# The ones and zeros beside the values come ahead of three quarters of the second pair's gathers

## The chip, the cores and the metric

The kernel runs on one core of one Trainium2 chip. The metric is the device time of one execution in microseconds (us), and the time of a kernel is the median of its runs. A TensorE matmul is written PE, its weight load PEld, VectorE is DVE, ScalarE is ACT, GpSimd is POOL, and SyncE, which here only issues DMAs, is SP.

## The reference, cut to what matters

Two layers are added to a state `x` of 4 sequences of 512 tokens of width 128. Each of them is an attention and a feed-forward part side by side.

```python
xn = layernorm(x)
x = x + linear_attention0(xn)          # causal, 16 heads of 8, gated
      + moe(xn)                        # 8 experts, top 2 of 8 by a router, FF = 512
xn = layernorm(x)
x = x + linear_attention1(xn)          # exp features, not causal, 16 heads of 8
      + local_transformer(xn)          # 2 layers: window-64 attention, 8 heads of 64, then gated FFN
```

The `local_transformer` takes `xn` of the second norm through `qkv`, a norm and a rotation of q and k, scores over a band of 64 keys, softmax, values, output projection, and a feed-forward part, twice.

## The kernel before, in words

The four sequences are handled as two pairs (`U = 2`): the first pair is b = 0, 1, the second b = 2, 3. Each sequence has `T = 4` tiles of 128 tokens. An order written out by hand, `make_plan`, gives each of the five engines its own list of stages; every engine walks its list in order and waits on semaphores. `put(name, ...)` appends a stage to all lists; an engine that has no work for a stage skips it.

The mixture of experts sorts tokens into 128-row tiles with indirect DMAs (`scatter`) into DRAM, runs the tiles (`moe_T`, `moe_H`, `moe_Y`), and SP stores each result tile to DRAM (`out_rows`). `gather(b, c)` on POOL (line 821) fetches, for sequence b and choice c (first or second expert), four tiles of 128 rows with four indirect DMAs. So the second pair needs 2 x 2 x 4 = 16 of them. `gather(2, 0)` first waits until all stores of the pair's tiles have landed. `combine(b)` on DVE (line 1334) waits for the eight gathers of b and adds the rows to x.

Behind the experts comes the second layer. Its local transformer is a pipeline of steps over 32 tiles (16 per inner layer); in step s each engine works on tile s, s-1, and so on, in the order of `STEPS`, with other stages put beside it as "early", "mid" and "late". Of the first steps these matter:

- The stage `layers` has work only on POOL: it waits until PE has projected all four sequences of the first layer (`proj_done`, B = 4), then sets a column of ones beside the values in `v_tiles` (line 886) and zeros `vb` (line 887) for each of the two sequences in flight, and raises `v_marked` twice.
- `project_qk` (PE, line 1706), `raw` (ACT, line 935), `squares` (ACT, line 942), `rotate1` (DVE, line 1351), `sums` (DVE, lines 1367 and 1369), `rotate2` (POOL, line 834), `rotate` (DVE, line 1360), `inverse_norms` (POOL, line 840), `scale` (POOL, line 847) and `transpose_qk` (PE, the helper of line 1529) bring q and k of a tile to the scores.
- `project_v` (PE, line 1712) and `values` (ACT, line 952): the value tile is copied from PSUM beside the ones. For the first tile `values` waits for `v_marked` too.
- Late in steps 0 and 1 stand the stages of the first pair's second linear attention: `l1_start` (POOL, line 893), `l1_qkv` for sequence 0 and 1 (PE, lines 1843 and 1846; ACT, line 1049; DVE, line 1450), `l1_feat` (PE, lines 1854 to 1859; ACT, line 1054), `l1_kv` (PE, line 1868; DVE, line 1454), `l1_num` (PE, line 1876; DVE, lines 1462 to 1469). After these come `combine(2)` and the norm of sequence 2 on DVE.

ACT's list in step 0 is raw, squares, values, then the copies of `l1_qkv`. PE's is project_qk, project_v, `l1_qkv(0)`, `l1_qkv(1)`, `l1_feat(0)`, and in step 1 project_qk, project_v, transpose_qk of tile 0, `l1_feat(1)`, `l1_kv`, `l1_num`. POOL's is rotate2 of tile 0, the two copies of `l1_start`, inverse_norms and scale of tile 0, rotate2 of tile 1. DVE's is rotate1 and sums of tile 0, the two value sums of `l1_qkv`, then rotate of tile 0, rotate1 and sums of tile 1, `l1_kv`, `l1_num`, combine(2). The second `l1_qkv` on PE writes PSUM banks that ACT must have read for the first.

Of the kernel before, what the change touches and what calls it, by code (L numbers as in the profile page):

```python
# [16 lines left out]
U = 2  # L17
# [103 lines left out]
def make_plan():  # L121
# [3 lines left out]
    def put(name, *rest, on=tuple(STEPS)):  # L125
        for engine in on:
            plan[engine].append((name,) + rest)

    def experts(k):

        for _ in range(k):
            s = at[0]
            if s <= SLOT_TILES + 1:
                if s == 0:
                    for j in range(MOE_SLOTS - 2):
                        put("moe_load", j)
                    for j in range(MOE_SLOTS - 1):
                        put("moe_rows", j)
                for name, j in (("moe_rows", s + MOE_SLOTS - 1), ("moe_load", s + MOE_SLOTS - 2), ("moe_T", s), ("moe_H", s - 1), ("moe_Y", s - 2)):
                    if 0 <= j < SLOT_TILES:  # L140
                        put(name, j)
                at[0] += 1
# [58 lines left out]
    first, second = range(U), range(U, B)  # L201
# [53 lines left out]
        experts(1)  # L255
    items(1, beside_second)
    experts(SLOT_TILES + 2 - at[0])
    for b in second:
        put("gather", b, 0)
        put("gather", b, 1)  # L260
    for name in ("att_T", "project0"):
        for b in second:
            put(name, b)
    put("layers", 0)

    beside = {}

# [59 lines left out]
def build(nc, A, out):  # L327
    with ExitStack() as ctx:
# [361 lines left out]
        def uses(j):  # L690

            return j // MOE_SLOTS + 1

        plan = make_plan()
        hidden_at = {stage[1:]: k for k, stage in enumerate(stage for stage in plan["PE"] if stage[0] == "hidden")}
        assert sorted((l, b) for b, l, j in hidden_at) == [(l, b) for l in range(L) for b in range(B) for j in range(3)]
# [1303 lines left out]
```

How the kernel before makes its waits and increments, by code:

```python
        def load(sp):  # L589
# [7 lines left out]
            for dst, src in ((cst[:], A["cst"]), (colv[:], A["colv"])):  # L597
                sp.dma_start(dst, src).then_inc(consts_loaded, 16)
            load_x(1)
            first = [(rW[:], A["L0_ffn_router_W"]), (rows[:], A["rows"].partition_broadcast(P)),
                     (w0[:, 0:384], A["L0_attn_w_qkv"]), (w0[:, 384:512], A["L0_attn_w_gate"]), (band_raw, A["band"])]
            for dst, src in first:
                sp.dma_start(dst, src).then_inc(first_loaded, 16)
            load_x(2)
            load_x(3)
            sp.wait_ge(zeros_set, 1)
            for rows_of in slot_rows:
                sp.dma_start(rows_of.rearrange("(j p) d -> p j d", p=P), bc(zero_row, 1, PAIR_TILES)).then_inc(zeros_stored, 16)
            for dst, src in ((wproj[:], A["L0_attn_w_proj"]), (b2ext[0:E, :], A["L0_ffn_b2"]),
# [17 lines left out]
        def make_consts(dve):  # L628
            dve.wait_ge(consts_loaded, N_CONSTS)
            nc.vector.tensor_copy(identb[:], ident)
            dve.wait_ge(first_loaded, N_FIRST)
            nc.vector.tensor_copy(bandb[:].rearrange("p i k -> p (i k)"), band_raw).then_inc(consts_made, 1)
# [1 line left out]
        def make_tables(dve):  # L635
            dve.wait_ge(small_loaded, 16 * 3)
            for l in range(L):
                for c in range(2):
                    for q in range(2):
# [86 lines left out]
                def values_before(b, l, t):  # L727
                    sp.wait_ge(v1_ready, tile_number(b, l, t) + 1)
                    if tile_number(b, l, t) >= U:
```

## Time and profile before

| | |
|---|---|
| time, median of 3 runs | 693.53 us (692.77 to 694.32) |
| profiled execution, its own time | 697.47 us |
| span of the trace | 695.7 us |
| mean granted TensorE clock | 0.956 of full speed |
| busy: PE, PEld | 595.3 us (86%), 449.7 us (65%) |
| busy: DVE, ACT, POOL | 461.4 us (66%), 380.9 us (55%), 376.3 us (54%) |
| DMA | 53.62 MB, mean 77 GB/s |

The span runs from the first to the last instruction of the trace; the time of the profiled execution has 1.8 us more around it. All positions below are in us from the start of the span. The stages of this change lie between 238 and 285 us.

### The profile page before, as it was taken

What the parts mean: (1) busy time and instruction counts of PE and PEld (TensorE: products, weight loads), DVE (VectorE), ACT (ScalarE), POOL (GpSimd) and SP (SyncE); (2) the same over time, 40 slices, a digit from 0 to 9 for tenths busy, and PEclk for the clock granted to TensorE, in tenths of its full rate; (3) what the DMA queues carried; (4) which work ended last, traced back from release to release, by engine and by line L of the source; (5) the groups of instructions that cost most, each with busy time, mean ns of one, the idle gap of its engine ahead of it and who ended that gap; (6) DMA issues with size and microseconds to landing.
All of it is one profiled execution on the core that took longest, in us unless ns stands there. A gap on an engine that the chain in (4) does not pass through costs nothing.

```text
span 695.7 us, 13707 instructions
## 1 busy us (share of the span) xinstructions
PE 595.3 (86%) x5096; PEld 449.7 (65%) x5096; DVE 461.4 (66%) x930; ACT 380.9 (55%) x690; POOL 376.3 (54%) x248
## 2 busy tenths in 40 slices
PE   3557888986988847669999999999999999998876
PEld 3355778876977724546776766666657667576754
DVE  5876673371597223786898895688965889764263
ACT  4236645368545416336777674766656667646331
POOL 4482235004771285446999784589745898633010
PEclk9978999999999968888999999999999999999999
DMA  9934468576784110000110110100100111001001
GB/s 278 311 111 142 115 187 231 141 198 181 189 252 115 58 49 16 1 15 17 32 33 17 32 29 5 25 19 22 33 16 16 25 24 27 22 13 51 1 1 31
DMA packets 41148, 53.62 MB, mean 77 GB/s; under 512 B 5061, under 2 KB 29434, under 8 KB 41082
## 3 DMA queue, kind: packets, MB, share of 16 engines
q1 hardware_dynamic: 39034, 48.54, 25.0%
q0 software_dynamic: 2048, 4.20, 2.0%
q8 instruction: 42, 0.69, 0.4%
q14 instruction: 24, 0.20, 0.1%
HBM read 36.09 MB, written 9.18 MB: 65 GB/s over the span
## 4 chain that ended last, share of the span: by engine, by line
PE 58%; DVE 16%; issue 9%; POOL 8%; ACT 7%; DMA 2%; SPq 0%; DVEq 0%; POOLq 0%; ACTq 0%
PE ps L1529 10%; PE ps L1706 6%; PE ps L1682 4%; PE ps L1674 4%; PE ps L1746 4%; PE ps L1794 3%; PE ps L1951 3%; PE ps L1938 3%; PE ps L1939 3%; PE ps L1774 3%; PE ps L1624 3%; PE ps L1712 3%; POOL slot_rows L810 2%; POOL arena L821 2%; DVE arena L1126 2%
## 5 line engine op out<-in xcount | busy, mean ns | idle before, releaser
L1529 PE MATMUL ps<-cst,arena 128*128 128x128 f32 x782 | 121.0, 286 | 44.6 <-DVE arena L1213 10.4
L1529 PEld LDWEIGHTS ps<-cst,arena 128*128 128x128 f32 x782 | 92.0, 146 | 74.9 <-issue 33.4
L840 POOL TENSOR_TENSOR rn<-ssq,cst 128x16 f32<-128x16 f32 x32 | 92.8, 2901 | 42.9 <-DVE ssq L1369 41.5
L847 POOL TENSOR_TENSOR arena<-arena,rn 128x1024 f32<-128x1024 f32 x32 | 72.2, 2256 | 44.9 <-DVE arena L1360 42.4
L834 POOL TENSOR_TENSOR arena<-arena,tabs 128x512 f32<-128x512 f32 x64 | 88.2, 1400 | 4.8 <-ACT arena L935 4.8
L800 POOL TENSOR_TENSOR arena<-arena 128x1152 f32<-128x1152 f32 x14 | 30.4, 2194 | 78.9 <-DVE arena L1213 50.6
L1351 DVE TENSOR_TENSOR arena<-arena,tabs 128x1024 f32<-128x1024 f32 x32 | 45.2, 1411 | 32.4 <-ACT arena L935 32.3
L1706 PE MATMUL ps<-wqkv,arena 128*128 128x512 f32 x128 | 62.7, 614 | 3.5 <-ACT arena L923 2.6
L935 ACT ACTIVATE arena<-ps 128x1024 f32<-128x1024 f32 x32 | 32.8, 1025 | 54.8 <-PE ps L1706 54.8
L1005 ACT ACTIVATE arena<-ps,arena 128x128 f32<-128x128 f32 x184 | 52.4, 369 | 13.1 <-PE ps L1674 12.7
L1682 PE MATMUL ps<-arena 128*128 128x128 f32 x368 | 52.9, 290 | 3.2 <-ACT arena L1011 3.1
L1674 PE MATMUL ps<-arena 128*128 128x128 f32 x368 | 52.2, 288 | 1.6 <-DVE slot L1325 0.9
L965 ACT ACTIVATE arena<-arena 128x1024 f32<-128x1024 f32 x32 | 33.9, 1058 | 33.2 <-DVE arena L1379 33.2
L1682 PEld LDWEIGHTS ps<-arena 128*128 128x128 f32 x368 | 48.4, 205 | 4.3 <-ACT arena L1005 3.9
L1674 PEld LDWEIGHTS ps<-arena 128*128 128x128 f32 x368 | 47.7, 202 | 4.5 <-ACT arena L999 1.2
L780 POOL TENSOR_TENSOR rstd<-ve,cst 128x4 f32<-128x4 f32 (+1 forms) x16 | 21.7, 1381 | 49.6 <-DVE ve L1121 49.5
L1245 DVE TENSOR_TENSOR arena<-ps,arena 128x576 f32<-128x576 f32 x32 | 24.2, 755 | 35.7 <-PE ps L1624 35.7
L810 POOL DMA_INDIRECT slot_rows<-arena,slot x32 | 33.2, 1036 | 27.0 <-DVE slot L1325 17.9
L1375 DVE TENSOR_REDUCE mx<-ps 128x8 f32<-128x1024 f32 x32 | 39.1, 1222 | 12.6 <-PE ps L1746 11.4
L1774 PEld LDWEIGHTS ps<-arena 128*64 128x64 f32 x1024 | 32.5, 137 | 22.9 <-issue 22.9
L821 POOL DMA_INDIRECT arena<-out_rows,slot x32 | 30.9, 965 | 23.7 <-DMA out_rows<-arena 14.6
L999 ACT ACTIVATE arena<-ps,arena 128x128 f32<-128x128 f32 x46 | 21.0, 456 | 41.4 <-PE ps L1529 31.9
(191 smaller groups left out, 1296.9 us busy)
## 6 DMA issues: line engine op xcount, KB each, us to landing
arena<-in_pack SPq DMA_DIRECT2D x46, 515.0 KB, 3.9
arena<-arena SPq DMA_DIRECT2D x56, 130.0 KB, 2.2
slot_rows<-arena SPq DMA_DIRECT2D x2, 1472.0 KB, 11.8
arena<-slot_rows SPq DMA_DIRECT2D x46, 64.0 KB
out_rows<-arena SPq DMA_DIRECT2D x46, 64.0 KB, 3.5
wqkv<-in_L_ffn_wqkv SPq DMA_DIRECT2D x1, 1536.0 KB
x<-in_x SPq DMA_DIRECT2D x4, 256.0 KB, 4.8
out<-x SPq DMA_DIRECT2D x4, 256.0 KB, 2.5
```

The costliest lines, as they stand in the source:

```text
L810: g.indirect_dma_start(slot_rows[p][:], bass.IndirectOffsetOnAxis(ap=slot[:, i, n:n + 1], axis=0), tiles(xhat, n // T, n % T), None).then_ ...
L821: g.indirect_dma_start(got[:, b % 2, (c * T + t) * P:(c * T + t + 1) * P], None, out_rows[b // U][:], bass.IndirectOffsetOnAxis(ap=slot[:, ...
L834: last = g.tensor_tensor(o[:, :, :, a:a + HD], q[:, :, :, c:c + HD], bc(tabs[:, l, 1, t, :, a:a + HD], 2, H1), ALU.mult)
L840: g.tensor_tensor(rn[:, b % 2], ssq[:, b % 2], mhalf, ALU.pow).then_inc(rn_ready, 1)
L847: g.tensor_tensor(qk, qk, bc(rn[:, b % 2], 2, D1), ALU.mult).then_inc(rotated, 1)
L1005: last = a.activation(cols(hidT[:, i % 2], c), cols(ps[:, h_bank(i)], c), ACT.Gelu, bias=pack_parts(i)[3][:, c:c + 1])
L1351: step(v.tensor_tensor(front["t1"][:, s].rearrange("p (q h d) -> p q h d", q=2, h=H1), front["qn"][:, s].rearrange("p (q h d) -> p q h d", ...
L1529: return nc.tensor.transpose(dst, src, ident)
L1674: last = mm(cols(ps[:, h_bank(j)], c), cols(pack_parts(j)[0], c), xsT[:, j % 2], start=True, stop=True)
L1682: last = mm(ps[:, Y_BANK, 0:P], cols(hidT[:, j % 2], c), cols(pack_parts(j)[1], c), start=(c == 0), stop=(c == FC - 1))
L1706: last = mm(ps[:, QK[c], :], tiles(hT, b, t), wqkv[:, l, c * 512:(c + 1) * 512], start=True, stop=True)
L1774: last = mm(ps[w * W:(w + 1) * W, OB[i], j * DV:(j + 1) * DV], probsT[:, b % 2, at:at + W], vals, start=True, stop=True)
```

## The change

The stage `layers` and the 16 gathers of the second pair change places in part. Four gathers (sequence 2, first choice) stay where they were. The stage `layers` follows them, and the other twelve gathers come behind it. Only POOL has work for these two kinds of stage, so only POOL's list changes; `att_T` and `project0` have no work on POOL. What each stage does and what it waits for stays the same.

```diff
     items(1, beside_second)
     experts(SLOT_TILES + 2 - at[0])
-    for b in second:
-        put("gather", b, 0)
-        put("gather", b, 1)
+    put("gather", U, 0)
     for name in ("att_T", "project0"):
         for b in second:
             put(name, b)
     put("layers", 0)
+    put("gather", U, 1)
+    for c in range(2):
+        put("gather", U + 1, c)
```

## Rows read from the trace of the kernel before

**Rows 1.** The page: busy time, share of the span and instructions of each engine.

```profile
PE 595.3 (86%) x5096; PEld 449.7 (65%) x5096; DVE 461.4 (66%) x930; ACT 380.9 (55%) x690; POOL 376.3 (54%) x248
```

**Rows 2.** Waits, 232 to 300 us: waiter <- awaited: total us, times, longest.

```profile
DVE arena L1450 <- PE ps L1846: 14.0, 2, 12.8
...
PE ps L1843 <- ACT arena L1049: 9.0, 1, 9.0
ACT arena L952 <- POOL arena L887: 8.5, 1, 8.5
```

**Rows 3.** Timeline of POOL: start, duration, line, operation, [idle before <- releaser].

```profile
238.34 1.04 POOL L821 DMA_INDIRECT arena<-out_rows,slot  x1 [14.56 <-DMA out_rows<-arena]
...
242.19 0.94 POOL L821 DMA_INDIRECT arena<-out_rows,slot  x1 [0.30 <-issue]
243.44 0.95 POOL L821 DMA_INDIRECT arena<-out_rows,slot  x1 [0.30 <-issue]
...
250.93 1.31 POOL L821 DMA_INDIRECT arena<-out_rows,slot  x1 [0.30 <-issue]
...
258.48 0.17 POOL L886 MEMSET arena<- 128x8 f32 x2
...
259.59 2.48 POOL L834 TENSOR_TENSOR arena<-arena,tabs 128x512 f32<-128x512 f32 x2
...
262.30 2.93 POOL L840 TENSOR_TENSOR rn<-ssq,cst 128x16 f32<-128x16 f32 x1
269.39 1.90 POOL L847 TENSOR_TENSOR arena<-arena,rn 128x1024 f32<-128x1024 f32 x1 [4.16 <-DVE arena L1360]
...
290.36 2.81 POOL L847 TENSOR_TENSOR arena<-arena,rn 128x1024 f32<-128x1024 f32 x1 [9.19 <-DVE arena L1360]
```

**Rows 4.** Timeline of ACT, 250 to 261 us.

```profile
250.13 1.06 ACT L942 ACTIVATE arena<-arena 128x1024 f32<-128x1024 f32 x1
259.74 0.60 ACT L952 ACTIVATE arena<-ps 128x512 f32<-128x512 f32 x1 [8.55 <-POOL arena L887]
260.23 2.42 ACT L1049 ACTIVATE arena<-ps,bl 128x512 f32<-128x512 f32 x4
```

**Rows 5.** Timeline of PE, 243 to 288 us.

```profile
243.63 0.79 PE L1661 MATMUL ps<-b2ext,arena 9*128 9x128 f32 x2
...
251.12 1.88 PE L1843 MATMUL ps<-arena,wl 128*128 128x512 f32 x4
252.84 1.05 PE L1846 MATMUL ps<-wl,arena 128*128 128x128 f32 x8
262.90 3.65 PE L1843 MATMUL ps<-arena,wl 128*128 128x512 f32 x4 [9.02 <-ACT arena L1049]
...
268.01 1.10 PE L1854 MATMUL ps<-arena,Rblk 128*128 128x512 f32 x2 [0.56 <-ACT arena L1049]
...
271.58 1.88 PE L1706 MATMUL ps<-wqkv,arena 128*128 128x512 f32 x4
...
275.54 1.04 PE L1529 MATMUL ps<-cst,arena 128*128 128x128 f32 x8
...
286.68 1.12 PE L1712 MATMUL ps<-wqkv,arena 128*128 128x512 f32 x2
```

**Rows 6.** Timeline of DVE, 268 to 288 us.

```profile
268.10 1.22 DVE L1360 TENSOR_TENSOR arena<-arena 128x1024 f32<-128x1024 f32 x1
...
285.31 2.31 DVE L1334 SCALAR_TENSOR_TENSOR x<-arena,wts,x 128x128 f32<-128x128 f32 x8
```

**Rows 7.** Windows: busy PE, PEld, DVE, ACT, POOL; granted clock, DMA share, GB/s.

```profile
256.00:257.00 1.00, 0.00 (x0) 0.00 (x0) 0.00 (x0) 0.00 (x0) 0.71 (x1) 0.54 0.23 66
...
266.00:267.00 1.00, 1.00 (x7) 0.60 (x6) 0.00 (x0) 0.66 (x2) 0.00 (x0) 0.84 0.00 0
...
290.00:291.00 1.00, 0.00 (x0) 0.00 (x0) 1.00 (x2) 0.00 (x0) 0.64 (x1) 0.61 0.00 0
...
275.50:284.00 8.50, 8.03 (x55) 6.62 (x54) 3.60 (x8) 2.88 (x6) 5.55 (x3) 1.00 0.07 16
```

## The prediction

> **What bounds the kernel now.** The page first: PE is busy for 86% of the span, so a spell in which it stands idle early in the second layer is a candidate for lost time [rows 1]. I then read the waits from 232 to 300 us, where POOL's gathers and the stage `layers` lie, and looked for one long wait that others repeat. There are three, and they are one chain. ACT's copy of the first value tile waits 8.5 us for POOL's zeros on line 887; PE's second `l1_qkv` waits 9.0 us for ACT's line 1049, which stands behind that copy in ACT's list; DVE's second value sum waits 12.8 us for PE's line 1846 [rows 2]. The timelines show what is at the head of it. POOL issues 16 gathers from 238.34 to 258.48 us, one each 1.25 us, then its memsets, and starts rotate2 at 259.59 [rows 3]. ACT ended squares at 251.19 and copies the values only at 259.74, with 8.55 us of idle time put down to POOL [rows 4]. PE stands still for 9.02 us until 262.90 [rows 5]. DVE does rotate of tile 0 only at 268.10, right behind the late value sum [rows 6], and POOL, which had ended the inverse norms at 262.30 + 2.93 = 265.23, waits another 4.16 us for that rotate and scales at 269.39 [rows 3]. PE transposes tile 0 at 275.54 [rows 5]. From there on each engine's list is walked without a wait for the gathers.
>
> **The change part by part.** POOL's four first gathers are untouched: the fourth ends at 242.19 + 0.94 = 243.13. What is new is that POOL then stands at the wait of `layers` for PE's last projection. That one ends at 243.63 + 0.79 = 244.42 [rows 5], which does not depend on POOL. So POOL, which did not wait there, waits 1.3 us, and the 12 other gathers are queued behind it. The memsets took 259.59 - 258.48 = 1.11 us [rows 3]; I take the start at 244.5 and the end at 245.6.
>
> ACT: the copy of the values then waits for the later of `v_marked` (245.6), squares (251.19 [rows 4]) and PE's first project_v (which ended before line 1843 could run far, about 251.3 us [rows 5]). So it starts at 251.35 instead of 259.74 and the 8.4 us are gone from ACT. Its two copies and squares for `l1_qkv(0)` follow in some 2.4 us [rows 4], perhaps 0.3 more because PE is just delivering the banks (251.12 + 1.88 = 253.00): they end at 254.6. SP's DMA of the first value tile goes out earlier too; it has nothing behind it before step 1, cost nothing.
>
> PE: the second `l1_qkv` starts at 254.9 instead of 262.90, 8.0 us earlier. Line 1843 took 3.65 us there at the lower clock, and 1.88 at 251.12 [rows 5]. From its start to that of `l1_feat(0)` it was 268.01 - 262.90 = 5.11 us; with the clock up it is 1.7 less for the four matmuls and as much as ACT allows, about 3.7. So `l1_feat(0)` stands at 258.6, project_qk of tile 1 (3.57 us later, 271.58 - 268.01) at 262.2, and project_v ends at 262.2 + (275.54 - 271.58) = 266.1, by the same rows. PE would be ready for the transposes of tile 0 at 266.1, that is 9.4 us earlier. Were this all that counts, the gain would be 9.4. It is not, and here lies the step that sets the sum.
>
> POOL: the twelve gathers took 258.48 - 243.44 = 15.04 us [rows 3]. They now start at 245.6 + 0.3 = 245.9 and end at 260.95. Rotate2 starts at 260.95 instead of 259.59, 1.36 us later: the new wait is paid here. With the two copies behind it, it takes 262.30 - 259.59 = 2.71, of which rotate2 itself is 2.41; the inverse norms take 2.93 [rows 3]. That gives 263.4 for rotate2's end, 263.66 and 266.6. DVE's rotate needs only rotate2 now, since its value sum is done by 258.3: it runs from 263.4 to 264.6 beside the inverse norms. So POOL no longer waits for it, and scales at 266.6. That operation took 1.90 us with DVE at rest and 2.81 with DVE busy [rows 3]; here DVE does rotate1 and sums of tile 1, so I take the middle, end at 269.0, with 268.5 and 269.4 as ends. PE's transposes start at 269.1 instead of 275.54: **6.4 us earlier** (5.9 to 6.9). What is late next is therefore POOL's own chain, 3.0 us behind PE.
>
> The clock: PE now stands idle from 266.1 to 269.1, after a pause of about 1 us at the wait for raw of tile 1. In the trace before, the granted clock fell during idle spells: in the spell from 252.84 + 1.05 = 253.9 [rows 5], where the window from 256 has a mean of 0.54, so the fall came near 256.1, 2.2 us after its begin; and in the one from 286.68 + 1.12 = 287.8, where the window from 290 has 0.61, so near 290.2, 2.4 us after it [rows 5, 7]. At the restart of 262.90 it was 1.2 GHz and rose to 2.4 near 266.3 (mean of 0.84 from 266), 3.4 us later [rows 7]: four matmuls cost 3.65 instead of 1.88 us, 1.8 more [rows 5]. The stretch from 275.5 to 284 ran at full clock [rows 7]. Now I expect the fall in or at the end of the new idle spell, and the restart at the transposes and `l1_feat(1)` at 1.2 GHz for about that 3.4 us. This work is on the path (transposes, `l1_feat(1)`, `l1_kv`, then DVE, then combine), so it costs **1.7 us** (0 to 2.4). The earlier restart at 262.90 paid the same price, but by the sum above that price vanishes in PE's slack against POOL. The Trainium skill (TensorE: Matmul & The Clock Gate, What's actually happening) says that the low clock is the default state and that activity releases it; by that rule a restart after an idle spell is slow whoever caused it, which is what these rows show, and it takes 1.7 of the 6.4 back.
>
> The Trainium skill (SBUF — State Buffer, the warning on DVE and DMAs from GpSimd) also says that GpSimd is locked out while DVE runs an operation in a two-port mode and cannot write descriptors. It speaks against moving gathers beside DVE work. The row at 250.93 us shows a size for it: a gather of 1.31 us beside DVE's rotate1 and sums, others 0.94 [rows 3]. The DVE work beside the gathers is the same after the change, save the second value sum of 0.69 us, which would touch one more gather: 0.4 us, inside the range.
>
> Combine: combine(2) stands at 285.31 before [rows 6] and some 5 us earlier after. Its last gather is now the eighth, issued by about 251; combine(3) needs the sixteenth, issued at 260.95, and comes after combine(2). Both are hidden by 20 us or more.
>
> Sum: -6.4 + 1.7 = -4.7 us. All later steps are copies of the old ones at an earlier time; nothing in them waits for something that did not shift. The profiled execution would take 697.47 - 4.7 = 692.8 us, its span 691.0. It lies 3.9 us above the median of the runs, as a level and not at a place that the change touches, so I subtract from the median: 693.53 - 4.7 = **688.8 us**.
>
> **The rivals.**
> A, the clock stays up. PE's new idle spell is 3.0 us, little more than the 2.2 to 2.4 us after which it fell before. If it does not fall ahead of the dense stretch, the gain is the full 6.4 us: 687.1. Against it: two thin spells stand in a row. By the skill's rule above it would need activity shortly before, which `l1_feat(0)` and project_qk give. Chance 0.22.
> B, POOL's chain grows. DVE's work now lies beside POOL's at new places: rotate beside the inverse norms, sums beside scale. If each of rotate2, inverse norms and scale takes 0.9 us more (2.81 - 1.90 [rows 3]) and three gathers 0.37, the transposes stand 3 to 4 us later, and with the slow restart the gain is about 1: 692.5. Chance 0.07.
> C, slower. The clock stays at 1.2 GHz from the restart at 269 to the end of `l1_num`, because the PE stretches there are cut by waits for DVE and ACT. That stretch is 275.5 to 284 in the trace before, with 8.0 us of PE work at full clock [rows 7]; at half clock it costs 8.0 more, against a gain of 6.4: +1.6, 695.1 us. It decides from the point where over 6.4 us of full-clock work is done at 1.2 GHz. [...] Against: the same stretch kept the full clock before, and a slow restart lasted 3.4 us. Chance 0.04.
> D, the release is another: ACT's wait is put down to the last semaphore, and could end with PE's project_v. The row puts ACT's start 0.1 us behind line 887 and 8.5 us behind project_v, so this is nearly excluded, as is that the gain is lost later by a wait on something fixed in time. 693.5, chance 0.04.
>
> **How the numbers follow.** My case, one slow restart, has 0.63; its own range is 687.5 to 690.3 (scale's bounds, 1.2 to 2.4 for the clock, and the 0.8 us that runs differ by). A to D have 0.22, 0.07, 0.04, 0.04. The range 686.2 to 691.0 takes in my case and most of A, and leaves out B, C, D and the tail of A. A measurement of this kernel can tell some 0.2% (1.4 us) from no change. Faster by more than that: 0.63 + 0.22 + a part of B and of D = 0.91. Within it: the rest of B and D, 0.05. Slower: C, 0.04.
>
> **What would show it.** Right: ACT's line 952 first at 251 to 252 us; PE's second line 1843 near 255; POOL's first memset at 244.5 with a wait for PE's line 1661; rotate2 near 261; POOL's line 847 first near 266.6 with no wait for DVE; PE's first transposes of tile 0 near 269 with an idle 3 us put down to POOL's line 847; granted clock 0.5 for some 3 us after about 269. Wrong: transposes before 267 (POOL is not the bound), or after 271 (B), or a combine(2) less than 4 us earlier than 285.31, or a combine(2) well earlier and an end that is not.

## The result, and the profile after

The changed kernel takes 690.08 us (median of 20 runs, 684.39 to 694.77), the kernel before beside it 693.30 us (20 runs, 691.25 to 697.58). The ratio is 0.9941, 95% interval 0.9919 to 0.9962: about 4.1 us faster (2.6 to 5.6); the two medians alone lie 3.2 us apart. One run of the changed kernel, of 694.77 us, counts as slow and is not in the ratio. Two more sets gave 0.9953 (0.9923 to 0.9983) and 0.9946 (0.9933 to 0.9960). The profiled execution took 688.34 us with a span of 686.5.

Lines of the changed kernel stand one higher than before (line 821 is now 822). The two profiled executions differ by 9.1 us, but not all of that is the change. PE's last projection of the first layer ends at 236.62 + 0.79 = 237.41 after, and at 244.42 before [rows 5]: 7.0 us earlier, though PE's list up to there is the same and waits for nothing that the change moves. So I count from that end. Two intervals carry the argument: **A**, to PE's transposes of tile 0, and **B**, to combine(2) on DVE. Before: A = 275.54 - 244.42 = 31.1, B = 285.31 - 244.42 = 40.9 [rows 5, 6].

POOL's timeline of the changed kernel; it answers to [rows 3]:

```profile
235.40 0.94 POOL L822 DMA_INDIRECT arena<-out_rows,slot  x1 [0.30 <-issue]
237.48 0.15 POOL L887 MEMSET arena<- 128x8 f32 x2 [1.14 <-PE ps L1662]
...
238.09 0.53 POOL L888 MEMSET arena<- 128x520 f32 x1
238.78 0.95 POOL L822 DMA_INDIRECT arena<-out_rows,slot  x1
...
253.04 0.94 POOL L822 DMA_INDIRECT arena<-out_rows,slot  x1 [0.30 <-issue]
254.00 2.50 POOL L835 TENSOR_TENSOR arena<-arena,tabs 128x512 f32<-128x512 f32 x2
256.44 1.37 POOL L894 COPY arena<-cst 128x16 f32<-128x16 f32 x2
257.77 2.93 POOL L841 TENSOR_TENSOR rn<-ssq,cst 128x16 f32<-128x16 f32 x1
260.85 1.90 POOL L848 TENSOR_TENSOR arena<-arena,rn 128x1024 f32<-128x1024 f32 x1
```

The new wait is there: POOL stands 1.14 us for PE's line 1662 with twelve gathers behind it. The old one is gone: line 848 has no wait for DVE, where it had 4.16 us. Rotate2 starts 254.00 - 237.41 = 16.6 us behind the last projection, against 259.59 - 244.42 = 15.2 before.

ACT and PE of the changed kernel, for [rows 4] and [rows 5]:

```profile
243.13 1.06 ACT L943 ACTIVATE arena<-arena 128x1024 f32<-128x1024 f32 x1
244.31 0.60 ACT L953 ACTIVATE arena<-ps 128x512 f32<-128x512 f32 x1
245.25 2.42 ACT L1050 ACTIVATE arena<-ps,bl 128x512 f32<-128x512 f32 x4 [0.34 <-PE ps L1844]
```
```profile
247.93 1.95 PE L1844 MATMUL ps<-arena,wl 128*128 128x512 f32 x4 [1.05 <-DVE arena L1451]
...
258.20 1.12 PE L1713 MATMUL ps<-wqkv,arena 128*128 128x512 f32 x2 [1.11 <-ACT arena L936]
262.80 1.66 PE L1530 MATMUL ps<-cst,arena 128*128 128x128 f32 x8 [3.47 <-POOL arena L848]
264.25 1.92 PE L1855 MATMUL ps<-arena,Rblk 128*128 128x512 f32 x2
265.96 1.34 PE L1856 MATMUL ps<-arena,cst 128*128 128x512 f32 x2
267.14 0.38 PE L1859 MATMUL ps<-Rblk,arena 128*128 128x128 f32 x2
```

ACT's wait of 8.55 us is gone, PE's of 9.02 us has shrunk to 1.05 (now for DVE's value sum). In their place stands one wait of 3.47 us for POOL's line 848. So A is 262.80 - 237.41 = 25.4: 5.7 us shorter. Behind it line 1855 takes 1.92 us, twice its usual 1.02. The windows show why, by the last number but two, the granted clock:

```profile
262.00:263.00 1.00, 0.20 (x2) 0.20 (x3) 0.00 (x0) 0.00 (x0) 1.00 (x2) 1.00 0.00 0
263.00:264.00 1.00, 1.00 (x7) 1.00 (x7) 0.00 (x0) 0.35 (x1) 1.00 (x2) 0.59 0.00 0
...
265.00:266.00 1.00, 1.00 (x3) 0.38 (x2) 0.00 (x0) 0.10 (x1) 1.00 (x2) 0.50 0.00 0
266.00:267.00 1.00, 1.00 (x3) 0.49 (x2) 0.00 (x0) 0.00 (x0) 1.00 (x1) 0.70 0.00 0
```

By these means the clock fell near 263.2, 0.4 us after PE had started again behind its idle spell, and rose near 266.6.

Combine(2) comes at 274.32, so B is 36.9: 4.0 us shorter. B - A has grown from 9.8 to 11.5.

```profile
274.32 2.30 DVE L1335 SCALAR_TENSOR_TENSOR x<-arena,wts,x 128x128 f32<-128x128 f32 x8
```

### The profile page after: what moved, and what is told of

Same layout as the page of the kernel before. It is cut to its first block, busy times and chain, and to the rows that moved or that the text cites. A ratio compares the mean times of both kernels' runs of the same rounds, so it can differ in the third digit from the quotient of the medians.

```text
span 686.5 us, 13707 instructions
## 1 busy us (share of the span) xinstructions
PE 592.7 (86%) x5096; PEld 447.0 (65%) x5096; DVE 460.4 (67%) x930; ACT 380.6 (55%) x690; POOL 375.3 (55%) x248
## 4 chain that ended last, share of the span: by engine, by line
PE 60%; DVE 17%; issue 8%; ACT 7%; POOL 6%; DMA 1%; SPq 1%; DVEq 0%; ACTq 0%; POOLq 0%
PE ps L1530 10%; PE ps L1707 6%; PE ps L1675 4%; PE ps L1747 4%; PE ps L1683 4%; PE ps L1795 3%; PE ps L1952 3%; PE ps L1939 3%; PE ps L1940 3%; PE ps L1625 3%; PE ps L1775 3%; PE ps L1713 2%; DVE arena L1127 2%; POOL arena L822 2%; DVE mx L1376 2%
## 5 line engine op out<-in xcount | busy, mean ns | idle before, releaser
L801 POOL TENSOR_TENSOR arena<-arena 128x1152 f32<-128x1152 f32 x14 | 30.4, 2192 | 73.2 <-DVE arena L1214 49.0
L1683 PE MATMUL ps<-arena 128*128 128x128 f32 x368 | 51.2, 284 | 3.3 <-ACT arena L1012 3.2
L1675 PE MATMUL ps<-arena 128*128 128x128 f32 x368 | 50.5, 281 | 1.8 <-ACT arena L913 0.9
L1683 PEld LDWEIGHTS ps<-arena 128*128 128x128 f32 x368 | 46.7, 199 | 4.2 <-ACT arena L1006 4.0
L1675 PEld LDWEIGHTS ps<-arena 128*128 128x128 f32 x368 | 46.1, 196 | 5.0 <-issue 1.4
L781 POOL TENSOR_TENSOR rstd<-ve,cst 128x4 f32<-128x4 f32 (+1 forms) x16 | 21.7, 1378 | 49.5 <-DVE ve L1122 49.4
L1775 PEld LDWEIGHTS ps<-arena 128*64 128x64 f32 x1024 | 32.5, 137 | 22.9 <-issue 22.9
L1000 ACT ACTIVATE arena<-ps,arena 128x128 f32<-128x128 f32 x46 | 21.0, 456 | 41.9 <-PE ps L1530 32.4
L822 POOL DMA_INDIRECT arena<-out_rows,slot x32 | 31.0, 970 | 23.6 <-DMA out_rows<-arena 14.6
```

Of the source, the lines that this page charges most:

```text
L822: g.indirect_dma_start(got[:, b % 2, (c * T + t) * P:(c * T + t + 1) * P], None, out_rows[b // U][:], bass.IndirectOffsetOnAxis(ap=slot[:, ...
L1675: last = mm(cols(ps[:, h_bank(j)], c), cols(pack_parts(j)[0], c), xsT[:, j % 2], start=True, stop=True)
L1683: last = mm(ps[:, Y_BANK, 0:P], cols(hidT[:, j % 2], c), cols(pack_parts(j)[1], c), start=(c == 0), stop=(c == FC - 1))
L1775: last = mm(ps[w * W:(w + 1) * W, OB[i], j * DV:(j + 1) * DV], probsT[:, b % 2, at:at + W], vals, start=True, stop=True)
```

## The experiments

All were timed beside the kernel before on the same chip, and each profile gives A and B. Medians in us; the experiments stand in three sets on three chips (e1 to e4, e5 to e8, e9 to e11), so the ratio is the number to compare. A and B are of one execution each.

| kernel | median | ratio to before (95%) | A | B | idle of PE ahead of A's end |
|---|---|---|---|---|---|
| before (its profile) | 693.3 | 1 | 31.1 | 40.9 | none |
| changed | 690.1 | 0.9941 (0.9919 to 0.9962) | 25.4 | 36.9 | 3.5 |
| e1, changed again | 691.4 | 0.9953 (0.9923 to 0.9983) | 25.4 | 36.9 | 3.5 |
| e2, ones after 8 gathers | 687.0 | 0.9898 (0.9866 to 0.9929) | 24.2 | 35.7 | 2.2 |
| e3, after 12 | 687.6 | 0.9915 (0.9885 to 0.9945) | 26.2 | 36.0 | none |
| e4, after 0 | 696.2 | 1.0052 (1.0031 to 1.0073) | 31.4 | 43.9 | 7.7 |
| e5, changed, idle spell filled | 686.9 | 0.9910 (0.9885 to 0.9935) | 26.5 | 36.3 | none |
| e6, 16 gathers, ones on DVE | 687.4 | 0.9912 (0.9889 to 0.9935) | 23.6 | 33.3 | none |
| e7, eight gathers late | 687.1 | 0.9900 (0.9881 to 0.9918) | 23.6 | 33.3 | none |
| e8, twelve late | 689.6 | 0.9947 (0.9929 to 0.9965) | 23.6 | 33.3 | none |
| e9, e7 with short waits filled | 684.9 | 0.9875 (0.9852 to 0.9898) | 21.7 | 31.4 | none |
| e10, e7 again | 686.3 | 0.9882 (0.9857 to 0.9906) | 23.6 | 33.3 | none |
| e11, changed, third time | 690.2 | 0.9946 (0.9933 to 0.9960) | 25.2 | 36.3 | 3.5 |

**The changed kernel again.** No edit.

> The changed kernel once more, beside the others of this set. Two intervals are read in each profile, both from the end of PE's last projection of the first layer (line 1661 of the kernel before). A: to PE's transposes of tile 0. B: to combine(2) on DVE. Before: A 31.1, B 40.9 us. My theory (POOL's chain sets A, and the idle spell of PE ahead of it costs a slow restart) expects A 25.4 and B 36.9 again, a gain of about 4 us against the kernel before. The theory that only the release of ACT counts expects a gain of 8 us, which the first profile does not have. If the clock plays no part, B - A must be 9.8 as before; with a slow restart it is 11.5.

A 25.4 and B 36.9, to 0.02 us the same intervals, although the last projection ended at 239.86 instead of 237.41. So the two intervals can be compared between profiles better than the spans can. e11 below shows that they too can differ: its B is 0.6 us shorter.

**Where the ones stand among the gathers: e2, e3, e4.** The stage `layers` moves behind 8, 12 or 0 of the 16 gathers. For e2, against the changed kernel:

```diff
     put("gather", U, 0)
+    put("gather", U, 1)
     for name in ("att_T", "project0"):
         for b in second:
             put(name, b)
     put("layers", 0)
-    put("gather", U, 1)
     for c in range(2):
         put("gather", U + 1, c)
```

> The ones and zeros come behind 8 gathers, not 4. POOL then does not wait for PE's last projection, and v_marked comes 4.9 us behind it, still before ACT wants it (6.9 us). My theory: POOL's chain starts 1.4 us earlier than with 4 gathers, A 24.0; B 35.5 with a slow restart of PE, 33.8 if the shorter idle spell of 2 us keeps the clock: 1.4 to 3 us faster than the changed kernel. The theory that the release of ACT alone sets the gain: ACT starts at the same time as in the changed kernel, so A and B as there, no difference.

Measured as expected for POOL's chain: ACT is released no earlier than in the changed kernel, since it did not wait for POOL there either, and A falls by 1.2 us all the same. POOL and PE of e2:

```profile
244.97 0.17 POOL L887 MEMSET arena<- 128x8 f32 x2
...
263.50 1.90 POOL L848 TENSOR_TENSOR arena<-arena,rn 128x1024 f32<-128x1024 f32 x1
```
```profile
265.46 1.09 PE L1530 MATMUL ps<-cst,arena 128*128 128x128 f32 x8 [2.24 <-POOL arena L848]
266.38 1.79 PE L1855 MATMUL ps<-arena,Rblk 128*128 128x512 f32 x2
```

The memset carries no wait any more. PE still waits 2.24 us for line 848, and the slow restart is still there (1.79 us in place of 1.02): an idle spell of 2.2 us is enough for it, in this profile. The whole gain in the medians is not in these intervals, though: e2 is 1.2 us ahead of the changed kernel in A and B and only 0.2 us at the fourth scale (74.3 us behind the last projection against 74.4 and 74.5), while the medians of the same set lie 4.5 us apart, with intervals that just overlap.

e3, against the changed kernel:

```diff
     put("gather", U, 0)
+    put("gather", U, 1)
+    put("gather", U + 1, 0)
...
     put("layers", 0)
-    put("gather", U, 1)
-    for c in range(2):
-        put("gather", U + 1, c)
+    put("gather", U + 1, 1)
```

> The ones and zeros come behind 12 gathers. v_marked comes 9.9 us behind the last projection, so ACT copies the values 3 us later than in the changed kernel, and PE is ready for the transposes of tile 0 3 us later, at about 25.0; POOL's chain would be ready at 24.0. My theory: A 25.0, PE hardly idle before it, clock kept, B 34.8: 2 us faster than the changed kernel although ACT is released 3 us later. The theory of ACT's release alone: 3 us slower than the changed kernel. If the clock plays no part: A 25.0, B 34.8 against 35.2 in the changed kernel, equal within the noise.

Here ACT is held again, by 3.56 us:

```profile
250.35 0.60 ACT L953 ACTIVATE arena<-ps 128x512 f32<-128x512 f32 x1 [3.56 <-POOL arena L888]
```

A is 26.2, later than in the changed kernel and 1.2 later than I expected, because ACT is released 3.4 us later and not 3.0, and because PE's idle spell now lies ahead of the second `l1_qkv` with the slow restart behind it: from that stage to `l1_feat(0)` it takes 5.2 us in place of 3.7. But B is 36.0, 0.9 shorter than in the changed kernel: nothing slow is left between the two. Releasing ACT 3 us later did no harm (687.6 us against 691.4 for the changed kernel in the same set, with intervals that overlap), where the theory of ACT's release alone expects 3 us more.

e4, against the changed kernel:

```diff
-    put("gather", U, 0)
...
     put("layers", 0)
+    put("gather", U, 0)
     put("gather", U, 1)
```

> The ones and zeros come ahead of all 16 gathers. POOL waits for PE's last projection with all gathers behind it. My theory: POOL's chain is 5.0 us later than in the changed kernel: A 30.4; PE idle for 8 us, slow restart, B 41.9: 1 us slower than the kernel before. The theory of ACT's release alone: the same as the changed kernel, 4 us faster than before.

All gathers behind POOL's wait for PE make the kernel slower than before, by 0.5%. POOL and PE of e4:

```profile
237.55 0.15 POOL L887 MEMSET arena<- 128x8 f32 x2 [21.62 <-PE ps L1662]
...
266.90 1.90 POOL L848 TENSOR_TENSOR arena<-arena,rn 128x1024 f32<-128x1024 f32 x1
```
```profile
268.86 1.97 PE L1530 MATMUL ps<-cst,arena 128*128 128x128 f32 x8 [7.66 <-POOL arena L848]
```

POOL waits 21.6 us for PE, then PE 7.7 us for POOL. ACT copies the values 7.85 us behind the last projection, against 15.3 in the kernel before, so its early release alone does not make the kernel faster. A is 31.4 as against 30.4 expected (the inverse norms took 3.92 us instead of 2.93, with DVE's rotate1 beside them), B 43.9 against 41.9: B - A is 12.5, with both the transposes and `l1_feat(1)` slow.

**The idle spell filled: e5.** Behind the matmul of `project_v` in the changed kernel:

```diff
+                    if tile_number(b, l, t) == 1:
+                        for _ in range(3):
+                            mm(ps[:, SCORE[0], :], tiles(hT, b, t), wqkv[:, l, 1024:1536], start=True, stop=True)
```

> The changed kernel, with three matmuls of 512 columns more on PE behind the project_v of tile 1, into a PSUM bank that the scores overwrite later; nothing reads what they write. They fill 2.6 us of the idle spell of 3.5 us ahead of the transposes of tile 0. My theory (the idle spell costs a slow restart): A 25.4 as in the changed kernel, B - A 9.8 in place of 11.5, B 35.2, so 1.7 us faster although PE does more work. If the 1.7 us have another cause (DVE or ACT beside it), B stays at 36.9.

B - A is 9.8 in place of 11.5, as expected: 1.75 us of PE's work less in the same stretch. It is the idle spell that slows it. A is 26.5 and not 25.4, because in this profile the clock stayed low for the first 10 us, PE came to the filler 2.2 us late (22.97 against 20.79 us behind the last projection for the project_v ahead of it), and scale took 2.48 us; the filler then ran 0.6 us past the end of scale. So only 0.6 us is left in B. By the ratios e5 is 2.1 to 3.0 us faster than the changed kernel in its three sets; that is more than the 0.6 us in B. At the fourth scale it is 0.3 to 1.2 us ahead, and the rest is open.

**The ones on DVE: e6.** All 16 gathers stay in one row; DVE sets the ones and zeros behind its last addition of the first layer, with the same wait for `proj_done` and the same semaphore. POOL's list loses the stage.

```diff
+                    if name == "layers":
+                        dve.wait_ge(proj_done, B)
+                        for u in range(U):
+                            for t in range(2):
+                                v.memset(v_own(u, t).rearrange("p (h d) -> p h d", h=H1)[:, :, D1:DV], 1.0)
+                            v.memset(vb[:, u], 0.0).then_inc(v_marked, 1)
```

> All 16 gathers in one row as in the kernel before, and the ones and zeros set by DVE, which is idle behind the last addition of the first layer. v_marked comes early and POOL waits for nothing. My theory: rotate2 of tile 0 starts 14.1 us behind the last projection (16.6 in the changed kernel), A 22.9, PE idle for 1 us, clock kept, B 32.6: 8 us faster than the kernel before, 4 faster than the changed one. The theory that the early ones alone set the gain: as the changed kernel.

Rotate2 starts 251.01 - 238.17 = 12.8 us behind the last projection (I expected 14.1; the gathers begin 7.02 us ahead of the end of the last projection here and 6.08 in the kernel before, and the one that took 1.31 us there took 1.03), and PE does not wait for POOL any more. A is 23.6 where I expected 22.9, B 33.3 where I expected 32.6. Both are 0.7 late because the bound is now PE, with the low clock in its first 9 us. By the ratio it is 6.1 us faster than the kernel before, where I expected 8.

**Gathers in POOL's hole: e7, e8.** e7, against e2: eight gathers, the ones, and the eight of sequence 3 late in step 1:

```diff
-    for c in range(2):
-        put("gather", U + 1, c)
+    for stage in ((3, 0), (3, 1)):
+        at_step(1, "late", "gather", *stage)
```

> Eight gathers (sequence 2), the ones and zeros, and the eight gathers of sequence 3 in the hole that POOL has in step 1, behind rotate2 of tile 1. My theory: POOL's chain to scale of tile 0 is then ahead of PE, A is PE's own 21.9, no idle spell, B 31.7; 9.2 us faster than the kernel before: about 684.5. POOL's gathers end at 33.3 and its inverse norms at 36.2, just ahead of DVE's rotate of tile 1. C, the interval to the transposes of tile 1: 48.8 before, 44.8 in the changed kernel, 39.6 here.

POOL of e7:

```profile
256.61 1.90 POOL L848 TENSOR_TENSOR arena<-arena,rn 128x1024 f32<-128x1024 f32 x1 [4.58 <-DVE arena L1361]
262.12 3.54 POOL L835 TENSOR_TENSOR arena<-arena,tabs 128x512 f32<-128x512 f32 x2 [3.61 <-ACT arena L936]
265.82 1.06 POOL L822 DMA_INDIRECT arena<-out_rows,slot  x1 [0.15 <-issue]
...
275.78 2.95 POOL L841 TENSOR_TENSOR rn<-ssq,cst 128x16 f32<-128x16 f32 x1
278.87 1.90 POOL L848 TENSOR_TENSOR arena<-arena,rn 128x1024 f32<-128x1024 f32 x1
```

POOL waits for the others again, so it is off the path. PE goes from project_v to the transposes without a pause. A is 23.6, not 21.9: PE's own chain is the bound, and in this profile its clock was low until 9.4 us behind the last projection (the 9.8 in the expectation of e9 is misread), which costs it the 1.7. By the ratio it is 6.9 us faster than the kernel before, where I expected 9.2. e6, which leaves all gathers in one row, has the same A and B and, at the fourth scale, the same 72.0 us, so what the place of the gathers wins here is that POOL is off the path, which e6 reaches as well. The second scale, of tile 1, stands 278.87 - 239.51 = 39.4 us behind the last projection, against 279.36 - 237.41 = 42.0 in the changed kernel, and the transposes of tile 1 (C of the expectation) 41.3, expected 39.6.

e8, against e7:

```diff
-    put("gather", U, 1)
...
-    for stage in ((3, 0), (3, 1)):
+    for stage in ((2, 1), (3, 0), (3, 1)):
         at_step(1, "late", "gather", *stage)
```

> As the one with eight gathers in step 1, but with twelve of them there: all but the first four. A and B as there (21.9 and 31.7), since combine(2) needs only four of the twelve. But POOL's gathers now end at 38.4 and its inverse norms of tile 1 at 41.3, later than DVE's rotate: C 44.4 in place of 39.6, 4.8 us slower than with eight: about 689.5. If the place of the gathers behind scale counted alone, the two would be equal.

A and B are those of e7, but the inverse norms of tile 1 come late:

```profile
279.28 0.94 POOL L821 DMA_INDIRECT arena<-out_rows,slot  x1 [0.30 <-issue]
280.25 2.94 POOL L840 TENSOR_TENSOR rn<-ssq,cst 128x16 f32<-128x16 f32 x1
283.34 1.90 POOL L847 TENSOR_TENSOR arena<-arena,rn 128x1024 f32<-128x1024 f32 x1
```

The second scale stands at 283.34 - 238.62 = 44.7, 5.4 us behind that of e7, and C is 46.7, expected 44.4. The median of the same set is 2.5 us higher than e7's (689.56 against 687.10). The hole holds eight gathers and not twelve. Of the 5.4 us, 1.6 are won back by the fourth scale (3.8 us are left there).

**The short waits filled, and repeats: e9 to e11.** To e7 are added five matmuls of 256 columns in PE's short waits: one ahead of each of the first two project_v, two ahead of the second `l1_qkv`, one ahead of `l1_feat(0)`.

```diff
+                def fill(n):
+                    for _ in range(n):
+                        mm(ps[:, SCORE[0], 0:256], tiles(hT, 0, 0), wqkv[:, 0, 0:256], start=True, stop=True)
```

> The kernel with eight gathers in step 1, with five matmuls of 256 columns more on PE in its short waits between the first project_qk and l1_feat, into a bank that nothing reads. In the profile with eight late gathers the granted clock stayed at 1.2 GHz until 9.8 us behind the last projection and A was 23.6; in those where it rose at 5 us PE's own chain would give 21.9. If the short waits are what keeps the clock down, it rises at about 5 us here and A is 22 to 22.5 (each filler can cost up to 0.4 us at the lower clock): up to 1.5 us faster. If they are not, A is 24 or later and nothing is gained.

> The kernel with eight gathers in step 1 once more. PE has no wait for POOL left, so A depends on the clock alone: 21.9 if it rises about 5 us behind the last projection, 23.6 if it rises at 9 to 10. B - A is 9.8 either way. Time as the first time, 687 us, 6 us faster than before; the theory that only the release of ACT counts has no place for a difference to the changed kernel.

> The changed kernel a third time, on the chip of the two others, so that they can be compared: A 25.4 whichever way the clock goes in the first 10 us, because POOL sets it; B 36.9 with the slow restart; 690 us, some 3 us slower than with eight late gathers. Should the slow restart be absent in this profile, B is 35.2.

e9 has the lowest median of the study: 684.9 us, 1.25% below the kernel before. Its A is 21.7, with the clock up 4.8 us behind the last projection; e10 has 23.6 with the clock up at 9.4. This does not show that the fillers did it. The profile of e9 is of its fastest run (680.97 us). The clock rose early in the profiles of e2 and e3 without any filler. It had also fallen later in e9, 2.0 us ahead of the end of the last projection against 4.3 in e10, and the first filler ran only 4.4 us behind that end. The changed kernel, without fillers and with the clock up early, comes to project_v of tile 1 at 20.79 us, e9 at 20.69 and e7 at 22.58. And the intervals of the ratios of e9 and e10 overlap. The changed kernel beside them took 690.2: 3.9 us above e10. Its A is 25.2, not 25.4, and B - A 11.2: the size of the slow restart varies by some tenths between profiles.

## Why the prediction was right

It gave 688.8 us (686.2 to 691.0), a gain of 4.7 us; measured were 690.1 us and, by the ratio, 4.1 us (3.2 by the medians). The waits came as forecast; one term was 1.0 us too small and another 0.5 us too large, and that the second takes back half of the first is luck. Point by point:

- **The released wait.** ACT's copy of the values starts 244.31 - 237.41 = 6.90 us behind the last projection; forecast 251.35 - 244.42 = 6.93. PE's second `l1_qkv` 10.5, forecast 10.5. Right.
- **The new wait.** POOL starts rotate2 16.6 us behind the last projection, forecast 16.5; 1.14 us of it is the wait for PE (3.13 us in e11, where PE's last projection ended later behind the gathers). e2, which has no such wait, shows its price: 1.2 us of A.
- **What is late next.** POOL's own chain, as forecast: the transposes wait 3.47 us for scale, forecast 3.0. A is 25.4, forecast 24.7 (269.1 - 244.42), so 5.7 us gained and not 6.4. **The term that was mis-sized** is the two copies of `l1_start`: 1.37 us, where I carried over 0.33 [rows 3]. DVE's rotate, freed from its wait, starts at 256.53 and runs beside them, for 1.23 us. I had put that rotate beside the inverse norms and charged nothing. Scale itself took 1.90, below my middle value, which gave back 0.5. The 0.4 us that the prediction held ready for a gather beside the second value sum did not come: that gather, at 250.54, took 0.94 us.
- **The slow restart.** B - A grew by 1.75 us, forecast 1.7. e5 shows its cause: with the idle spell filled, B - A is 9.8 again. That the low clock is the default state and that activity releases it is what the Trainium skill states (TensorE: Matmul & The Clock Gate, What's actually happening). The low clock behind the idle spells of 3.47 us (changed kernel) and 2.24 us (e2) agrees with it.
- **A uniform shift behind it.** From the fourth to the last of the 32 scales it takes 306.41 us before and between 306.37 and 306.41 in all twelve other profiles. What is won ahead of that stretch arrives at its end whole. Ahead of it, between B and the fourth scale, 0.5 us of the 4.0 went again (0.2 of 4.6 in e11); why is not shown. Behind it, in the last 60 us, another 1.4 went in this profile, where the clock fell to a mean of 0.75 for 5 us and stayed at 1.00 before:

```profile
655.00:660.00 5.00, 3.04 (x21) 2.54 (x20) 4.83 (x27) 1.50 (x3) 1.02 (x1) 0.91 0.01 2
660.00:665.00 5.00, 5.00 (x16) 3.14 (x16) 1.74 (x6) 2.89 (x4) 1.01 (x1) 0.75 0.00 0
```

  That belongs to the execution and not to the change. e11 is the same kernel and keeps the clock there:

```profile
655.00:665.00 10.00, 8.04 (x46) 5.74 (x45) 7.36 (x33) 4.44 (x7) 2.03 (x2) 1.00 0.00 1
```

  From the last scale to the end it takes 66.8 to 66.9 us in five profiles (before, e5, e8, e9, e11) and 68.1 to 68.5 in the eight others. So the 9.1 us between the two profiled executions are made of 7.0 us won ahead of the change, 3.5 won by it up to the fourth scale, and 1.4 lost at the end. The forecast for the profiled execution (692.8, measured 688.34) missed by the part ahead of the change.
- **The rivals.** A (clock kept) did not happen in any of three profiles of the changed kernel; e5 has it by construction. B (POOL's chain grows) is where the mis-sized term belongs: 1.0 us, not 3 to 4. C did not happen: the slow stretch lasted about 3.4 us. e4 shows how the change could have come out slower: the same wait with all gathers behind it costs 6.0 us of A, 5.0 by a later rotate2 and 1.0 by the inverse norms. D is excluded by ACT's row. The prediction put 0.06 of the chances of B and D to a gain of over 1.4 us, which their own prices (a gain of 1 us and none) do not give.
- **Its signs.** Counted from the last projection, the rows stand where it said. One sign of being wrong, a combine(2) less than 4 us earlier, is met by a hair if B is taken for it: 3.98 us in the changed kernel and 4.0 in e1, but 4.6 in e11. The forecast was 4.7, and what is missing is the mis-sized term.

What stays open: the medians of e2, e3 and e5 lie 2 to 4.5 us below those of the changed kernel, and their profiles show at most 1.2 us of that at the fourth scale. The account of these kernels rests on A and B, not on the medians. The runs of the changed kernel spread over 684.4 to 694.8 us, those of the kernel before over 691.3 to 697.6. The stretch ahead of the change ended anywhere from 237.4 to 244.4 us in thirteen profiles with the same instructions in it. Which runs fell where can't be told without their traces.

## What to carry to other kernels

When a long wait is removed, walk the list of every engine up to the next point where two meet: here 8.4 us were gone from ACT, and 5.7 arrived, because the engine that had to do the moved work became the bound. A tiny stage that others wait for belongs at the first place where its own wait is already met (behind eight gathers, not four), and bulk work of the same engine belongs in that engine's next hole, as far as the hole holds, or stays where it is if another engine can do the tiny stage (e6). The first of these rests on A and B; the ratios of the whole times of e2 and the changed kernel have intervals that just overlap. An idle spell left over on PE has a second price, the slow restart behind it, so a gain that ends in an idle spell is worth less than its length.

## What was not expected of the hardware

- Small POOL operations beside DVE work: the two copies of 128x16 took 1.37 us beside DVE's rotate (in the changed kernel and e2; 1.36 in e4, 1.35 in e5) and 0.33 us alone (before, e3, e7). It is not any DVE work that does this. In e6 DVE's value sum, which reads PSUM, ran beside them, and they took 0.33 us (in e6 its line is 1449 and that of the copies 886):

```profile
253.37 0.69 DVE L1449 TENSOR_TENSOR arena<-ps,rows 128x512 f32<-128x512 f32 x1 [3.12 <-PE ps L1845]
253.45 0.33 POOL L886 COPY arena<-cst 128x16 f32<-128x16 f32 x2
```

- The clock fell while PE was busy. Ahead of the end of the last projection PE alternates between lines 1660 and 1661 without a pause for over 7 us, and in all thirteen profiles the clock fell in that stretch, 1.5 to 6.7 us ahead of its end. That activity releases the clock, as cited above, does not explain these rows. Before:

```profile
241.00:242.00 1.00, 1.00 (x6) 0.72 (x6) 0.00 (x0) 0.00 (x0) 0.89 (x1) 1.00 0.23 66
242.00:243.00 1.00, 1.00 (x5) 0.66 (x5) 0.00 (x0) 0.00 (x0) 0.81 (x1) 0.72 0.22 66
243.00:244.00 1.00, 1.00 (x3) 0.78 (x4) 0.00 (x0) 0.00 (x0) 0.69 (x2) 0.50 0.21 53
```

- After the last projection the clock was low until 4.0 to 5.3 us behind it in seven profiles and until 9.4 to 10.4 us in six, with the same instructions on PE: line 1843 of `l1_qkv(0)` then took 2.8 to 3.3 us instead of 1.88. In kernels where PE is the bound this is some 1.8 us of A (e9 has 21.7, the others 23.6, with 0.1 us for the fillers); in the changed kernel it would be hidden behind POOL.
- A set of 28 steady steps repeats to 0.05 us in thirteen profiles of ten kernels. What differs between executions lies in front of it and behind it.
